# A decoder layer on eight cores: the last two blocks of each recurrence chunk reordered, output gates projected inside the last chunk, and the heads centred in one row of eight

**Trace summary.** How to read it: one execution, slowest core, us unless ns; L and a number is a source line. 1 busy time by engine, 2 the same in 40 slices (tenths; PEclk the granted TensorE clock), 3 DMA queues, 4 the chain that set the end, 5 groups by cost and what they waited for, 6 DMA issues and landing times.

```text
span 686.1 us, 12105 instructions; the slowest of 8 cores (680.1 to 686.1 us)
## 1 busy us (share of the span) xinstructions
PE 585.8 (85%) x3778; PEld 403.8 (59%) x3782; DVE 488.4 (71%) x1382; ACT 321.1 (47%) x818; POOL 348.9 (51%) x909
## 2 busy tenths in 40 slices
PE   7999778988998998899899868786676897979997
PEld 6344467877777787777778732464553445563333
DVE  5788878999999999999999976347696046590112
ACT  2577624555544555554465515325524760642111
POOL 6244797888888888888888740150080600200000
PEclk9999869999999999999999979999889899999999
DMA  3223200000000000000000007153000000741600
GB/s 96 63 75 101 100 0 1 2 1 2 1 1 2 1 1 2 1 1 2 1 1 2 1 1 214 44 164 77 1 1 1 13 1 1 276 148 61 260 16 9
DMA packets 12640, 30.04 MB, mean 44 GB/s; under 512 B 2544, under 2 KB 9328, under 8 KB 10272
## 3 DMA queue, kind: packets, MB, share of 16 engines
q1 hardware_dynamic: 12576, 29.26, 13.5%
HBM read 29.13 MB, written 0.13 MB: 43 GB/s over the span
## 4 chain that ended last, share of the span: by engine, by line
PE 52%; DVE 20%; POOL 16%; ACT 6%; issue 5%; DMA 0%; POOLq 0%; DVEq 0%; ACTq 0%
PE PS L1139 6%; PE PS L1181 5%; PE PS L1620 4%; PE PS L1232 4%; PE PS L1242 4%; DVE scratch L2009 3%; PE PS L1203 3%; PE PS L1508 3%; POOL scratch L478 2%; PE PS L1333 2%; DVE PS L1760 2%; PE PS L1191 2%; PE PS L1599 2%; PE PS L1553 2%; PE PS L1214 2%
## 5 line engine op out<-in xcount | busy, mean ns | idle before, releaser
L1181 PE MATMUL PS<-scratch 128*128 128x128 f32 x572 | 76.0, 284 | 8.0 <-DVE scratch L1748 4.7
L1181 PEld LDWEIGHTS PS<-scratch 128*128 128x128 f32 x572 | 71.2, 197 | 14.1 <-POOL scratch L615 6.9
L1748 DVE SCALAR_TENSOR_TENSOR scratch<-PS,cw,scratch 128x511 f32<-128x511 f32 (+2 forms) x72 | 48.7, 739 | 13.3 <-ACT scratch L813 13.2
L1760 DVE TENSOR_TENSOR PS<-scratch,PS 128x96 f32<-128x96 f32 (+1 forms) x192 | 52.4, 273 | 6.6
L1139 PE MATMUL PS<-xT,scratch 128*128 128x512 f32 x128 | 56.5, 597 | 0.1
L1203 PE MATMUL PS<-scratch 128*128 128x72 f32 x252 | 43.0, 294 | 15.2 <-ACT scratch L853 15.2
L1203 PEld LDWEIGHTS PS<-scratch 128*128 128x128 f32 x252 | 34.1, 196 | 26.3 <-ACT scratch L853 23.2
L845 ACT ACTIVATE scratch<-PS,scratch 128x128 f32<-128x128 f32 x112 | 32.3, 386 | 28.0 <-POOL scratch L646 28.0
L1728 DVE TENSOR_TENSOR scratch<-PS,scratch 128x512 f32<-128x512 f32 x64 | 43.6, 681 | 2.0 <-PE PS L1181 1.5
L853 ACT ACTIVATE scratch<-PS 128x256 f32<-128x256 f32 x63 | 24.3, 385 | 43.8 <-PE PS L1214 43.8
L1760 DVE TENSOR_TENSOR scratch<-scratch,PS 128x256 f32<-128x256 f32 (+1 forms) x128 | 44.3, 346 | 0.0
(11 more groups left out here) (286 smaller groups left out, 1567.6 us busy)
## 6 DMA issues: line engine op xcount, KB each, us to landing
scratch<-w_gate_up SPq DMA_DIRECT2D x10, 1024.0 KB, 9.2
scratch<-w_qkva SPq DMA_DIRECT2D x32, 128.0 KB, 2.1
kept<-w_gate_up SPq DMA_DIRECT2D x4, 1024.0 KB, 7.4
scratch<-w_down SPq DMA_DIRECT2D x10, 128.0 KB, 8.2
kept<-w_o SPq DMA_DIRECT2D x1, 1024.0 KB, 9.4
kept<-slots SPq DMA_DIRECT2D x1, 1024.0 KB, 5.9
KQ<-w_gate_up SPq DMA_DIRECT2D x1, 1024.0 KB, 5.5
VO<-w_gate_up SPq DMA_DIRECT2D x1, 1024.0 KB, 4.7
```

Of the source, the lines that this page charges most:

```text
L1181: ins = nc.tensor.matmul(PS[:, DOT_FIRST[m % 2], :].rearrange("p (a t s) -> p a t s", t=C, s=HALF)[:, :, :, s], pick[:, s, :], own_block[: ...
L1748: ins = nc.vector.scalar_tensor_tensor(out=acc[:, u % 4, j:L], in0=PS[:, u % 6, 0:L - j], scalar=cw[:, h, 5 * q + 3 - j:5 * q + 4 - j], in ...
L1760: return nc.vector.tensor_tensor(out=out, in0=from_half[:, :, t0 - s0:t1 - s0], in1=err.unsqueeze(2).to_broadcast([P, NP, t1 - t0, HALF]), ...
```

**Old kernel.**

- time, median of 2 runs: 716.46 us (700.22 and 732.71)
- profiled execution, slowest core: 687.93 us, span 686.1 us
- spans of the eight cores: 680.1 to 686.1 us
- mean granted PE clock of the cores: 0.950 to 0.967
- busy share: PE, DVE, ACT, POOL: 85%, 71%, 47%, 51%
- recurrence: about 84 to 410 us
- from there to the cross-attention's first DVE instruction: 410 to 456 us

**Reference program.**

```python
def step(S, ins):                       # per batch, 8 heads, 128x128 state, 512 tokens in sequence
    qt, kt, vt, at, bt = ins
    err = einsum('bhvk,bhk->bhv', S, kt) - vt
    Sn = at[..., None] * S - bt[..., None, None] * err[..., None] * kt[:, :, None, :]
    ot = einsum('bhvk,bhk->bhv', Sn, qt)
    return (Sn, ot)
...
o = (o - o.mean(-1)) / sqrt(o.var(-1) + 1e-05) * ln_g + ln_b    # per head, over its 128 values
g = sigmoid(x @ Wg)
return (o * g) @ Wo
```

**Modification.**

1. **Third and fourth block of a chunk, PE.** The transposes of the keys go from i = 3 to i = 2; `dots_first` of block 4o+5 goes from i = 2 to i = 3; the two halves of the state's turning stand on either side of the second `dots_first` at i = 3; two repeated matmuls (`again`) are dropped.
2. **ACT.** `keys_turned` goes from i = 3 to i = 2, ahead of the copy of the turned errors; both halves of `scale_state` go behind that copy, with the keeping of the decays between them. At i = 0 `clear_errors` goes behind the copy.
3. **POOL.** At i = 1 the mask of the next gram comes ahead of the decays. The constants `center` and `first_rows` are made before the last outputs are awaited.
4. **Last chunk.** Gates 0 to 4 are projected in blocks 61 to 63, their sigmoids follow on ACT.
5. **Behind the recurrence.** All eight heads are centred in a row over four banks (2 to 5); the squares have a buffer of eight (A); both deviations come after them; gates 5, 6, 7, the spreads and the first two output projections are interleaved anew; DVE normalizes in pairs.
6. **SP.** The gate weights of heads 2 to 7 go to another place (the end of the keys' memory) and are loaded with the output weights during chunk 14; `xa_q` and `xa_o` are loaded after all gates are projected.

```diff
@@ SP
-            sp.wait_ge(outputs_ready, NBLK)
-            sp.wait_ge(gate_projected, 2)
+            sp.wait_ge(keys_turned_ready, NCH - 1)
             sp.dma_start(wg_late, w_gate[:, 2:H]).then_inc(gate_weights_loaded, 16)
             sp.dma_start(wo_sb, w_o).then_inc(wo_loaded, 16)
-            for dst, src in ((ctxt, ctx_keys), (xwkv, xa_kv), (xwq, xa_q), (xwo, xa_o), (mcol_i[:, :], mask_cols)):
+            sp.wait_ge(outputs_ready, NBLK)
+            for dst, src in ((ctxt, ctx_keys), (xwkv, xa_kv), (mcol_i[:, :], mask_cols)):
...
             sp.wait_ge(gate_projected, H)
+            for dst, src in ((xwq, xa_q), (xwo, xa_o)):
+                sp.dma_start(dst, src).then_inc(cross_inputs_loaded, 16)
@@ POOL
-                    if i == 1:
-                        work_out_decays(nc.gpsimd, me, o + 1, range(HALF, HALF + 3))
                 if i in (1, 2) and m // 2 + 2 < NBLK // 2:
                     own_gram(m // 2 + 2)
+                if i == 1 and o + 1 < NCH:
+                    work_out_decays(nc.gpsimd, me, o + 1, range(HALF, HALF + 3))
...
-            pool.wait_ge(outputs_ready, NBLK)
...
+            pool.wait_ge(outputs_ready, NBLK)
@@ ACT
-                if i == 0 and o + 1 < NCH:
-                    if o > 0:
-                        clear_errors(o + 1)
...
-                    if 1 <= o < NCH - 1:
-                        scale_state(o, 0)
-                if i == 3:
-                    if 1 <= o < NCH - 1:
-                        scale_state(o, 1)
                     if o + 1 < NCH:
                         keys_turned(o)
                 errors_turned(m)
+                if m >= NBLK - 3:
+                    gate(m - NBLK + 3)
+                if i == 0 and 0 < o < NCH - 1:
+                    clear_errors(o + 1)
+                if i == 2 and 1 <= o < NCH - 1:
+                    scale_state(o, 0)
                 if i == 2 and o + 1 < NCH:
                     decay_ends(o + 1)
...
+                if i == 2 and 1 <= o < NCH - 1:
+                    scale_state(o, 1)
+            gate(2)
+            gate(3)
+            gate(4)
             nc.scalar.activation(unread[:, 3:4], eps_col[:, 1:2], ACT.Sqrt)
+            for n in range(NP):
+                act.wait_ge(centered_kept, n + 1)
+                nc.scalar.activation(sq[:, n], VO[:, n], ACT.Square).then_inc(squares_ready, 1)
+            for w in range(2):
                 act.wait_ge(variance_ready, w + 1)
...
+            gate(5)
             for h in range(H):
-                if h in (1, 2):
-                    gate(h + 5)
+                if h in (2, 4):
+                    gate(h // 2 + 5)
@@ PE
-                if i == 3 and o + 1 < NCH:
+                if i == 2 and o + 1 < NCH:
...
-                if i == 3 and o + 1 < NCH and o > 0:
-                    turned_state(o + 1)
                 if i > 0 and m + 2 < NBLK:
-                    for later in ((3,), (4, 5), (6,))[i - 1]:
-                        if NB * o + later < NBLK:
-                            dots_first(NB * o + later, 2 if later == 6 else 0)
+                    dots_first(NB * o + (3, 4, 5)[i - 1])
+                if i == 3 and o > 0 and o + 1 < NCH:
+                    turned_state(o + 1, 0)
+                if i == 3 and o + 1 < NCH:
+                    dots_first(NB * o + 6)
+                if i == 3 and o > 0 and o + 1 < NCH:
+                    turned_state(o + 1, 1)
...
+                if m == NBLK - 3:
+                    gates(0, 1)
+                if m == NBLK - 2:
+                    gates(1, 2)
+                    gate(2, 0)
+                if m == NBLK - 1:
+                    gate(2, 1)
+                    gates(3, 5)
...
+            def gate(h, k):
+                wait(pe, gate_weights_loaded, 32)
+                wait(pe, decayed_dots_ready, NBLK - 1 if h == 0 else NBLK)
+                wait(pe, gate_ready, h - 1)
...
             def less_mean(n):
-                wait(pe, centered_kept, n - 1)
-                nc.tensor.matmul(PS[:, 4 + n % 2, :], center, VO[:, n], start=True, stop=True).then_inc(centered_ready, 1)
+                wait(pe, centered_kept, n - 3)
+                nc.tensor.matmul(PS[:, 2 + n % 4, :], center, VO[:, n], start=True, stop=True).then_inc(centered_ready, 1)
...
-            for n in range(4):
+            for n in range(NP):
                 less_mean(n)
             variances(0)
-            for n in range(4, NP):
-                less_mean(n)
-            gate(2)
-            gate(3)
             variances(1)
+            gates(5, 6)
             spread_rstds(0)
-            gate(4)
-            gate(5)
+            gates(6, 7)
             out_project(0)
+            out_project(1)
+            gates(7, 8)
             spread_rstds(1)
-            gate(6)
-            gate(7)
-            for h in range(1, H):
+            for h in range(2, H):
                 out_project(h)
```

82 lines of the change are left out of this document (35 added, 47 removed).

**Effect.** Faster: a run takes 2.7% less time than it did.

The changed kernel takes 668.68 us (median of 11 runs, lowest 666.88); the kernel before, run beside it, 699.87 us (median of 10, lowest 686.34). In some executions of most kernels here, seven of the ten of the kernel before among them, two cores or more are granted less clock and run over 10 us longer; the ratios leave such executions out, and comparisons of cores leave such cores out (the others are called undisturbed). The ratio of the comparison is 0.9729, with a 95% interval of 0.9712 to 0.9746: about 18.6 us of 686, and not the 31 us between the medians.

What follows compares the result with a forecast made beforehand. The prediction took the recurrence as a relay that DVE nearly fills, its waits ended by PE. Terms 6.0 (loop) + 1.4 (last chunk) + 11.3 (behind the recurrence) = 18.7 us off 687.93 gave 669.2 us, range 658 to 698.

Steps and rivals of the forecast that it cites:

- The trip at i = 2: Loop, third block of a chunk: errors copied and turned earlier, so the effects are read 0.24 us earlier per chunk.
- The trip at i = 0: Loop, first block of a chunk: clearing moves behind ACT's copy of the errors, 0.19 us less per chunk.
- The loop's sum: Chunks 1 to 14: 0.24 + 0.19 = 0.43 us each, 6.0 us in all, bounds 0 and 15.1.
- Last chunk: Blocks 61 and 62: gates fill PE's idle time and keep its clock, 1.4 us less, bounds 0.5 and 2.2.
- Behind the recurrence: Last output to the cross-attention's first DVE instruction: 35.0 us instead of 46.3, 11.3 less, bounds 5.6 and 13.
- What stands behind L1916: From the cross-attention's first DVE instruction to the end: not costed, the sum stopped ahead of it.
- Loads at nothing: xa_q and xa_o, issued at about 22 to 23.3 us, land at 35.0, just when needed; costed at nothing.
- The rival of late loads: Cross-attention waits for its loads, sharing engines with the experts' loads: 2.0 us late, 671.2 us; chance 0.08.
- that the trip at i = 2 gains nothing: Loop, third block: the keys' eight copies end after the errors are turned; costs the 6.0, 675.2 us; chance 0.13.
- That all waits of the loop go: Loop: both waits of a chunk end, 15.1 us gained instead of 6.0, 660.1 us; chance 0.08.
- PE losing its clock in the loop: Loop: PE granted 0.50, at least 0.61 us per trip in 56 blocks, 34 us, 703 us; chance 0.05.

Runs made afterwards that it cites:

- act_old: The changed kernel with ACT alone back in its old order at i = 2 and 3, half of scale_state ahead of the keys' copies; lowest time 675.49 us.
- dots_together: The changed kernel with the third dots_first of a chunk moved back on PE from i = 3 to i = 2; lowest time 667.82 us.
- mask_behind: The changed kernel with POOL's mask of the gram behind the decays again; 667.25 us.
- clear_ahead: The changed kernel with ACT clearing the errors' buffer ahead of its copy of the errors at i = 0 again; 671.09 us, ratio 0.9761.
- gates_behind: The changed kernel with gates 0 to 4 projected behind block 63, their sigmoids behind the loop; ratio 0.9844, lowest 675.71 us.
- warm: The changed kernel with eight repeated transposing matmuls into a free bank while PE waits ahead of the context's projections; ratio 0.9701, median 666.12 us.
- fills_early: The changed kernel with POOL making the cross-attention's constants before it gates the odd heads; ratio 0.9687, lowest 663.59 us.
- fills_warm: The changed kernel with both POOL's cross-attention constants made early and eight repeated matmuls in PE's wait; ratio 0.9683, lowest 665.16 us.
- four_heads: The changed kernel with DVE normalizing heads 0 to 3 before gating head 0 and taking the second reciprocal; 679.83 and 678.20 us, with disturbed cores.
- all_behind: The changed kernel with gates 0 to 4 behind the recurrence, centring over two banks and four heads normalized first; lowest 676.61 us.

**Why the prediction was right, and where it was not.**

The forecast of 669.2 us stands 0.5 from the measured 668.68. That it came so close is luck: two terms were off, the loop to one side and the part behind L1916 to the other, and they nearly cancel (1.6 us more gained, 2.2 given back, and 0.5 ahead of block 4 that differs by core).

- **The trip at i = 2** (predicted 0.24 us, measured 0.31). Mechanism and place were right: PE turned the errors 0.32 us behind them as predicted, the keys' copies ended 0.95 behind them (predicted 0.96 to 1.06). The term was mis-sized: from L1207 to L1787 it takes 1.77 us, where I had taken the 1.84 of the last chunk's i = 0, a trip at which PE has other work in front. act_old shows that ACT's list carries it, dots_together and mask_behind that neither of the other moves is needed by itself.
- **The trip at i = 0** (0.19 predicted, 0.20 measured). clear_ahead takes away exactly this. The sum added the two trips as if they were independent. They are not: in act_old, without the new order at i = 2, the step there is longer than before the change by 0.21 us or more, as much as i = 0 has gained. With both moves in place this costs nothing, since ACT's copy no longer waits for POOL's decays.
- **The loop's sum** (6.0 predicted, 7.6 measured). From block 8 to 60 the gain is 6.8 in 13 chunks, 0.52 each, so 7.3 for 14. The other 0.3 lies in the first step of chunk 1, 6.92 us before and 6.37 after on core 5; seven cores have it at 6.8 to 7.0 before and one at 5.35, and after they have 5.15, 6.4 or 6.7, so this isn't put down to the change.
- **Last chunk** (1.4 predicted, 1.3 measured on core 5; the eight cores had 16.2 to 17.0 us before and have 15.5 after, so 0.7 to 1.4). The clock stays at 1.0; the gates fit; 0.61 goes, 1.57 becomes 0.87. Without the gates (gates_behind) 1.2 comes back with the half clock.
- **Behind the recurrence** (35.0 predicted, 35.10 measured). The chain held up to L1916, to 0.2 us at each step: the first reciprocal ends at 12.8 (predicted 13.0), head 0's gate product at 16.3 (16.4), the first product of the projection starts at 16.5 (16.4), POOL gates head 7 until 28.7 (28.6). Undoing the five gates, the banks and DVE's order costs 8.4 us, 0.92 of which are the slower product that the kernel before didn't have; the remainder of the 11.3 was not taken apart.
- **What stands behind L1916: the step that failed.** The sum ended there and took the rest as unchanged, which amounts to a term of nothing. It was 2.2 us to the bad on the slowest core. 1.7 of them are PE's clock at L1412. The prediction had POOL's constants end the stretch at 35.0 and PE's last products at 34.4, but it didn't ask what PE does meanwhile: it idles 2.24 us instead of 1.55 and starts the projections at half its clock. warm gives the 1.7 back with no wait removed; fills_early removes the cause. The remaining 0.5 is the clock too on core 5: 25 us behind L1916 the next eight projections take 3.78 us at a granted clock of 0.50, where the kernel before had 3.12 at 0.61. From core to core this part differs by more (226.1 to 229.9 us in warm, where no core loses its clock at the projections), and on three cores of the changed kernel the 1.7 us don't arise, so the 2.2 are the difference of the slowest cores and not a constant.
- **Loads at nothing.** They landed 7 us ahead. The bound of 11.7 us had been measured at the end of a long list; with only the experts behind them they took 4.1 and 5.7. The rival of late loads is out. By the rule of the Trainium skill that stood beside it (DMA: Bandwidth & Descriptors, "Two DMAs through the same engine are not ordered"), that descriptors of one queue start in order, the loads would land early; the trace agrees, 5.7 us with three experts issued right behind.

Of the other rivals: that the trip at i = 2 gains nothing is out (4.88). That all waits of the loop go is out: DVE's step at i = 0 still holds 0.42 us over 4.73. The slower one, PE losing its clock in the loop, did not come: from 130 to 384 us the changed kernel shows

```profile
130.00:384.00 254.00, 221.14 (x1750) 193.46 (x1750) 239.16 (x835) 142.81 (x482) 216.13 (x664) 1.00 0.03 9
```

a granted clock of 1.00 with idle times of 0.45 to 0.7 us at every trip. Frequent short gaps, of which the Trainium skill (TensorE: Matmul & The Clock Gate, "A second HAM failure mode: psum-queue depth-cycling") warns, did not make it swing here. But that rival was right about the mechanism in the wrong place: the clock was lost behind the loop, at one longer gap.

**What to carry to other kernels.**

In a relay between engines, look at what the copying engine has in front of the copy when the data arrives: one 0.4 us instruction moved behind it (the clearing) was worth 0.2 us in each of 14 chunks, while two moves on engines with room were worth nothing alone. Look also at an engine outside the relay that keeps its own pace: as long as a later copy waits for it, time gained before that copy is lost again there. When a stretch gets shorter, cost the first work behind it too: the engine that now finishes early waits longer there, and if it is PE it may start its next burst at half its clock. Fills that depend on nothing belong ahead of work that waits for others.

**What was not expected of the hardware.**

At one place, ahead of the context's projections, ten kernels leave PE idle for 2.24 us. On 47 of their 70 undisturbed cores the eight projections then ran wholly or partly at half the clock; in the kernel before (1.55 us idle), fills_early (1.36), warm and fills_warm it was none of 30. The Trainium skill (TensorE: Matmul & The Clock Gate, "HAM oscillation — how this bites in real kernels") says that a wait between bursts of matmuls sends the clock back to half, so that the next burst starts slow; these rows agree with that. The waits of the kernel described there are longer, about 3 to 5 us; here 2.24 us were enough on most cores.

It isn't a matter of the gap's length alone. With the same 2.23 us ahead of head 0's projection, five of six undisturbed cores of four_heads lost the clock there; in all_behind, with the same idle time behind the same work of PE from the variances on, none did, and one of eight at the later gap. The kernel before idles 2.20 us ahead of its first output projection and keeps a clock of 1.00 on all eight cores. And of four_heads' six cores each lost it once, either here or ahead of the projections. What decides between them wasn't settled.

The second surprise is the product of head 0 in four_heads and all_behind. DVE's product of a head with its gate takes 0.62 to 0.69 us everywhere else and 1.61 when it starts together with POOL's product of the next head, on all sixteen cores of the two traces. A reordering that brings two such products together can cost more than the order itself.
